# Decoder kernel on one Trainium2 core: inverse norms of q and k by one elementwise power on GpSimd

## The chip, the cores and the metric

The kernel runs on one core of a Trainium2 chip. The metric is the device time of the whole program in microseconds, as the median of several runs. A core has five engines that run their own instruction streams and meet at semaphores: TensorE (PE; its weight loads are listed as PEld), VectorE (DVE), ScalarE (ACT), GpSimd (POOL) and SyncE (SP, which here only issues transfers). The times of instructions come from one execution that the hardware profiler recorded.

## What is computed

A post-norm decoder layer on 16 sequences of 256 tokens of width 128: self-attention with 16 heads of width 64 (with two null keys per head, ALiBi and a causal mask), cross-attention to 64 context tokens, and a grouped linear feed-forward, each followed by a residual sum and a layer norm without scale. The part that matters here is the normalisation of the queries and keys of each head to length one:

```python
def _l2norm(t):
    return t / jnp.maximum(jnp.linalg.norm(t, axis=-1, keepdims=True), 1e-12)
...
q = _l2norm(q) * q_scale
k = _l2norm(k) * k_scale
sim = jnp.einsum('bhid,bhjd->bhij', q, k) * ATTN_SCALE
```

## The kernel before

The tokens of a sequence lie on the 128 partitions, in two tiles t = 0 and 1 of 128 tokens. One iteration i of `schedule` works on one sequence, and it is a software pipeline written out by hand: it holds the self-attention of sequence i, the cross-attention and feed-forward of sequence i-1 (flag c), the projections, norms and transposes of q and k of sequence i+1 (flag a), and the first layer norm of sequence i+2 (flag d). Odd iterations also load and merge one group of feed-forward weights (flag w). Each engine executes its list in the order in which it is written; nothing is reordered. There are 16 iterations, of which 15 (i = 0 to 14) have flag a and so contain the code that changes.

The inverse norms of sequence n = i+1 pass through these steps, for each tile t:

- `square_qk` (ACT, L1291) squares the q half and the k half of `qk[t]` into `sq`; `sum_squares` (DVE, L957) reduces each half to 16 sums in `ssq`, and `floor_squares` (DVE, L963) applies the floor 1e-24 in place and raises `ssq_ready`. `ssq[:, t, :]` is 128 x 32.
- `qk_seed` (ACT, through `rsqrt_seed`, L1245 and L1247) makes a first value by Ln and Exp, scaled by `SEED_SCALE`, into `lnq` and `seedq`, and raises `qkseed_ready`.
- `norms` (DVE, through `newton`, L857, L859, L861) waits for it, does one Newton step with `newt` as scratch, writes `rn` and raises `rn_ready`.
- `norm_qk` (POOL, L1510) waits for `rn_ready` and multiplies q and then k in place by `rn`, two instructions of 128 x 1024.
- `turn_qk` (PE, L548) transposes q and k; `copy_qT` (DVE, L994) and `copy_kT` (ACT, L1310) take them from PSUM. `null_scores` (DVE, L972, L976, L978) also waits for `rn_ready` of both tiles.

On DVE the order after the fourth cross-attention shift is: `sum_squares(i+1, 0, 0)`, a copy `copy_pT` (L1028), `sum_squares(i+1, 0, 1)`, `floor_squares(0)`, cross denominators 0 (L1066, L1068), `copy_pT(i, 8)`, cross denominators 1, `norms(i+1, 0)`, `copy_pT(i, 10)`, both `sum_squares(i+1, 1, ...)`, `floor_squares(1)`, `add_y(i, 1)` (L1034), `ln2_begin` (L847, L850, L853), `norms(i+1, 1)`, `ln2_end` (L857 to L870, which raises `x1_ready`), `ln1_begin(i+2)`, `null_scores(i+1)`, `copy_v` (L989), `add_y2` (L1073) and then the four copies of qT, between parts of the third and the first layer norm. On POOL it is `norm_probs` (L1519), `spread_context` (L1539, L1543), `norm_cross(i-1)` (L1526, two instructions of 128 x 1024), `norm_qk(i+1, 0)`, a wait for `x1_ready`, `norm_qk(i+1, 1)`, `x1_plus_bias`, `x2_plus_bias`:

```python
if a:
    norm_qk(i + 1, 0)
    pool.wait_ge(x1_ready, i + 1)
    norm_qk(i + 1, 1)
```

On ACT, `qk_seed(i+1, 0)` stands ahead of `copy_pT(i, 9)` (L1334), and `qk_seed(i+1, 1)` between the first two copies `copy_xpT` (L1367), which are followed by the seed of the second layer norm. PE weighs the values (`weigh_values`, L600) with each `pT` as soon as its copy is there.

Of the kernel before, what the change touches and what calls it, by code (L numbers as in the profile page):

```python
# [34 lines left out]
ALU = mybir.AluOpType  # L35
# [3 lines left out]
P = 128  # L39
NB, SEQ = 16, 256  # L40
NT = SEQ // P
# [72 lines left out]
def program(nc, x, ctxT, gamma, w_q, w_kv, wqT, wvT, wout, nk, nvT, q_scale, k_scale,  # L114
            xwq, xwk, xwv, xbq, xbk, xbv, xwoT, xbo, w1b, w2T, b2, ident_in, dist_in, nullbias_in,
            hmask_in, hmask2_in, out):
    with ExitStack() as ctx:
# [49 lines left out]
        ssq = sb("ssq", [P, NT, 2 * H])  # L167
        lnq = sb("lnq", [P, NT, 2 * H])
        seedq = sb("seedq", [P, NT, 2 * H])
        newt = sb("newt", [P, NT, 2 * H])  # L170
        rn = sb("rn", [P, NT, 2 * H])
# [138 lines left out]
        qk_squared = sem("qk_squared")  # L310
        qkseed_ready = sem("qkseed_ready")
        nullraw_copied = sem("nullraw_copied")
# [520 lines left out]
        def _(dve):  # L833
# [43 lines left out]
            def scale_rows():  # L877


                dve.wait_ge(s_loaded, 16 * 4)  # L880
                dve.scalar_tensor_tensor(out=kscale[:], in0=qks2[:, 0:1], scalar=-ATTN_SCALE * SEED_SCALE,
                                         in1=qks2[:, 1:2], op0=ALU.mult, op1=ALU.mult).then_inc(kscale_ready, 1)
# [10 lines left out]
            def null_squares():  # L893
                dve.wait_ge(n_loaded, 16 * 3)
                steps.mark(dve.tensor_tensor(nksq, nkrow[:, 0:DH], nkrow[:, 0:DH], ALU.mult))
                steps.mark(dve.scalar_tensor_tensor(out=nksc[:, 0:DH], in0=nksc[:, 0:DH],
                                                    scalar=-ATTN_SCALE * SEED_SCALE, in1=nksc[:, DH:2 * DH],
                                                    op0=ALU.mult, op1=ALU.mult))
# [62 lines left out]
            def floor_squares(t):  # L961
                steps.wait(dve)
                dve.tensor_scalar(ssq[:, t, :], ssq[:, t, :], 1e-24, None, ALU.max).then_inc(ssq_ready, 1)  # L963

            def norms(n, t):
                dve.wait_ge(qkseed_ready, NT * n + t + 1)
                newton(seedq[:, t, :], ssq[:, t, :], newt[:, t, :], rn[:, t, :], 0.5 * SEED_SCALE).then_inc(rn_ready, 1)

# [125 lines left out]


            ln1_begin(0)
            ln1_end(0)
# [14 lines left out]
            split_m(1)  # L1112
            norms(0, 0)
            sum_squares(0, 1, 0)
# [3 lines left out]
            split_m(2)  # L1118
            norms(0, 1)
            split_m(3)  # L1120
# [14 lines left out]
            def iteration(i, w, g):  # L1135
# [44 lines left out]
                if c:  # L1180
                    cross_denominators(i - 1, 1)
                if a:
                    norms(i + 1, 0)
                copy_pT(i, 10)
# [5 lines left out]
                ln2_begin(i)  # L1190
                if a:
                    norms(i + 1, 1)
                ln2_end(i)
# [45 lines left out]
        def _(act):  # L1239
# [52 lines left out]

            def qk_seed(n, t):
                act.wait_ge(ssq_ready, NT * n + t + 1)
                rsqrt_seed(ssq[:, t, :], lnq[:, t, :], seedq[:, t, :], SEED_SCALE).then_inc(qkseed_ready, 1)

            def copy_nullraw(n):
# [86 lines left out]
            copy_nkT()  # L1384
            qk_seed(0, 0)
            square_qk(0, 1, 0)
            square_qk(0, 1, 1)
            qk_seed(0, 1)
            copy_nullraw(0)
# [10 lines left out]
            def iteration(i, w, g):  # L1400
# [41 lines left out]
                if a:  # L1442
                    square_qk(i + 1, 1, 0)
                    square_qk(i + 1, 1, 1)
                if a:
                    qk_seed(i + 1, 0)
                copy_pT(i, 9)
# [4 lines left out]
                if c:  # L1452
                    copy_xpT(i - 1, 0)
                if a:
                    qk_seed(i + 1, 1)
                if c:
# [48 lines left out]
        def _(pool):  # L1505
            def norm_qk(n, t):
                pool.wait_ge(rn_ready, NT * n + t + 1)
                for k in range(2):
                    v = qk[t][:, HD * k:HD * (k + 1)].rearrange("p (h d) -> p h d", d=DH)
                    pool.tensor_tensor(v, v, rn[:, t, H * k:H * (k + 1)].unsqueeze(2).broadcast_to([P, H, DH]),  # L1510
                                       ALU.mult).then_inc(qk_normed, 1)
# [145 lines left out]
```

## Time and profile before

| what | value |
|---|---|
| time, median of 3 runs | 1008.93 us (1008.55 to 1009.18) |
| time of the profiled execution | 1014.34 us |
| its span, first to last instruction | 1012.2 us |
| mean granted TensorE clock | 0.969 of full speed |
| PE / DVE / ACT / POOL busy | 84% / 79% / 65% / 42% of the span |
| POOL multiplication of q or k, 128 x 1024 | 1913 ns each, 64 of them |

The busy shares are means over the span; a matmul's busy time is modelled. The idle time of an engine matters only where what it does next is on the path that sets the end, so the sections below read the order of events within an iteration.

### The profile page before, as it was taken

Reading aid. Unit: us, or ns where it says so; the run is one execution under the profiler, and the core shown is the slowest. Engines: PE = TensorE matmul, PEld = TensorE weight load, DVE = VectorE, ACT = ScalarE, POOL = GpSimd, SP = SyncE. Lnnn points to the kernel's source line nnn. Section 1 sums busy time; section 2 is a strip of 40 time slices with the busy share of each in tenths; the row PEclk is TensorE's granted clock in tenths of the full one; section 3 lists DMA queues with packets and bytes.
Section 4 is the critical chain, followed back from the end, with each engine's and each line's share of the span. In section 5 each row is a group of like instructions: output and inputs, shape, how many; then the busy total and the mean of one; then the engine's idle time right before and its main releaser. Section 6 shows DMA issues by size and latency. Waiting matters only on the chain.

```text
span 1012.2 us, 18717 instructions
## 1 busy us (share of the span) xinstructions
PE 849.9 (84%) x6181; PEld 663.4 (66%) x6181; DVE 802.7 (79%) x2564; ACT 660.7 (65%) x1938; POOL 425.7 (42%) x356
## 2 busy tenths in 40 slices
PE   6898888888888898888889889888888888888774
PEld 5667666765766676576767657666765766676552
DVE  6665779788888978898897888788787988888545
ACT  4475767757685766767676675767667576766532
POOL 0244162543616253361635346173534617253431
PEclk9799999999999999999999999999999999999795
DMA  6000000000100000000100001000100001000000
GB/s 189 6 1 6 6 27 7 6 12 6 28 12 6 6 13 26 6 6 12 27 6 7 11 6 28 11 6 7 27 11 7 6 12 27 1 6 6 6 1 10
DMA packets 26414, 15.56 MB, mean 15 GB/s; under 512 B 4304, under 2 KB 25552, under 8 KB 26320
## 3 DMA queue, kind: packets, MB, share of 16 engines
q1 hardware_dynamic: 26320, 14.38, 5.0%
q8 instruction: 50, 0.82, 0.3%
q14 instruction: 44, 0.36, 0.1%
HBM read 12.27 MB, written 2.10 MB: 14 GB/s over the span
## 4 chain that ended last, share of the span: by engine, by line
PE 45%; DVE 25%; ACT 18%; issue 6%; POOL 4%; DMA 2%; DVEq 0%; ACTq 0%; POOLq 0%
PE psY L600 12%; ACT pr L1319 9%; PE psS L566 6%; PE psT L586 5%; PE psS L636 4%; ACT sq L1291 3%; POOL pr L1519 3%; PE psJ L441 3%; PE psS L548 3%; PE psJ L443 2%; PE psJ L442 2%; DVE xp L1061 2%; DVE xmax L1059 2%; DVE ssq L957 2%; ACT xpT L1367 2%
## 5 line engine op out<-in xcount | busy, mean ns | idle before, releaser
L1519 POOL TENSOR_TENSOR pr<-pr,rden 128x512 f32<-128x512 f32 x192 | 192.9, 1040 | 379.2 <-ACT pr L1319 195.8
L600 PE MATMUL psY<-val,pT 128*128 128x128 f32 x1536 | 206.5, 281 | 31.3 <-ACT pT L1334 23.7
L1319 ACT ACTIVATE pr<-pr,nmin 128x256 f32<-128x256 f32 (+1 forms) x512 | 225.3, 443 | 10.8 <-DVE nmin L1004 10.2
L600 PEld LDWEIGHTS psY<-val,pT 128*128 128x128 f32 x1536 | 186.6, 193 | 41.8 <-issue 22.2
L1004 DVE CUSTOM_DVE_ANT_0 pr<-psS,alibi,nullmin 128x256 f32<-128x256 f32 (+1 forms) x512 | 183.7, 414 | 26.4 <-PE psS L566 24.4
L1510 POOL TENSOR_TENSOR qk<-qk,rn 128x1024 f32<-128x1024 f32 x64 | 121.1, 1913 | 88.8 <-DVE x L870 50.2
L586 PE MATMUL psT<-ident,pr 128*128 128x128 f32 x768 | 116.9, 279 | 20.2 <-POOL pr L1519 20.2
L566 PE MATMUL psS<-kT,qT 64*128 64x256 f32 (+1 forms) x1024 | 111.7, 346 | 19.3 <-DVE nmin L1004 12.9
L586 PEld LDWEIGHTS psT<-ident,pr 128*128 128x128 f32 x768 | 88.9, 143 | 39.9 <-POOL pr L1519 32.7
L566 PEld LDWEIGHTS psS<-kT,qT 64*128 64x128 f32 x1024 | 78.2, 189 | 48.5 <-DVE nmin L1004 19.4
L1319 ACT ACTIVATION_READ_ACCUMULATOR pr<-pr,nmin 128x1 f32 x512 | 96.6, 189 | 0.0
L1304 ACT ACTIVATE val<-psJ 128x512 f32<-128x512 f32 x112 | 66.5, 594 | 25.6 <-PE psJ L443 25.1
L1059 DVE TENSOR_REDUCE xmax<-psS 128x8 f32<-128x512 f32 x64 | 43.9, 686 | 49.1 <-PE psS L636 49.1
L1334 ACT ACTIVATE pT<-psT 128x512 f32<-128x512 f32 x112 | 65.4, 585 | 26.3 <-PE psT L586 26.1
L957 DVE TENSOR_REDUCE ssq<-sq 128x16 f32<-128x1024 f32 x64 | 76.3, 1211 | 7.3 <-ACT sq L1291 5.9
L1283 ACT ACTIVATE qk<-psJ 128x512 f32<-128x512 f32 x80 | 47.5, 594 | 51.5 <-PE psJ L443 50.0
L441 PE MATMUL psJ<-wqk_hi,xnT_hi 128*128 128x512 f32 x128 | 61.9, 484 | 19.8 <-DVE xnT_lo L951 19.2
L1526 POOL TENSOR_TENSOR xp<-xp,xrden 128x1024 f32<-128x1024 f32 x32 | 60.9, 1902 | 29.2 <-DVE xrden L1068 28.5
L1367 ACT ACTIVATE xpT<-psT 128x512 f32<-128x512 f32 x64 | 37.7, 592 | 53.8 <-PE psT L660 53.7
L1028 DVE COPY pT<-psT 128x512 f32<-128x512 f32 x80 | 54.2, 677 | 21.6 <-PE psT L586 21.6
L548 PE MATMUL psS<-ident,qk 128*128 128x128 f32 x512 | 68.6, 278 | 2.3 <-DVE qT L994 2.3
L441 PEld LDWEIGHTS psJ<-wqk_hi,xnT_hi 128*128 128x128 f32 x128 | 24.9, 195 | 65.1 <-issue 31.5
(138 smaller groups left out, 1663.5 us busy)
## 6 DMA issues: line engine op xcount, KB each, us to landing
w1s<-w1b SPq DMA_DIRECT2D x8, 258.0 KB, 2.9
xin<-x SPq DMA_DIRECT2D x16, 128.0 KB, 2.1
xres<-x SPq DMA_DIRECT2D x16, 128.0 KB, 2.1
w2s<-w2T SPq DMA_DIRECT2D x8, 256.0 KB, 3.2
out<-x SPq DMA_DIRECT2D x16, 128.0 KB, 1.8
pr<-w_q SPq DMA_DIRECT2D x1, 512.0 KB, 3.8
pr<-w_kv SPq DMA_DIRECT2D x1, 512.0 KB, 5.0
pr<-wvT SPq DMA_DIRECT2D x1, 512.0 KB, 4.5
```

The costliest lines, as they stand in the source:

```text
L441: pe.matmul(dst, hi, whi, start=True, stop=False)
L548: mm = pe.transpose(psS[isk][:, P * j:P * (j + 1)], qk[t][:, col:col + P], ident[:])
L566: mm = pe.matmul(psS[score_bank(t, c)][:, keys * j:keys * (j + 1)], qT[r, h // 2, P * t:P * (t + 1)], kT[r, h // 2, 0:keys], start=True, s ...
L586: mm = pe.transpose(psT[c % 2][:, P * j:P * (j + 1)], pr[t][:, h, P * kt:P * (kt + 1)], ident[:])
L600: mm = pe.matmul(psY[t], pT[c % 4][:, P * j:P * (j + 1)], val[:, kt, P * h:P * (h + 1)], start=(blk == 0), stop=False)
L957: steps.mark(dve.tensor_reduce(ssq[:, t, H * half:H * (half + 1)], sq[:, HD * half:HD * (half + 1)].rearrange("p (h d) -> p h d", d=DH), A ...
L1004: dve.tensor_tensor_reduce(pr[t][:, h, :], psS[score_bank(t, c)][:, keys * j:keys * (j + 1)], alibi[:, h, SEQ - keys:SEQ], 1.0, nullmin[:, ...
L1304: act.activation(val[:, c // 4, 512 * (c % 4):512 * (c % 4) + 512], psJ[c % 2][:], ACT.Copy).then_inc(v_copied_act, 1)
L1319: act.activation(pr[t][:, h, :], pr[t][:, h, :], ACT.Exp, bias=nmin[:, t, h:h + 1], scale=-1.0, accum_out=dparts[:, t, h, 0:1]).then_inc(e ...
L1334: act.activation(pT[c % 4][:], psT[c % 2][:], ACT.Copy).then_inc(pT_copied_act, 1)
L1510: pool.tensor_tensor(v, v, rn[:, t, H * k:H * (k + 1)].unsqueeze(2).broadcast_to([P, H, DH]), ALU.mult).then_inc(qk_normed, 1)
L1519: pool.tensor_tensor(pr[t][:, hs, :], pr[t][:, hs, :], rden[:, t, hs].unsqueeze(2).broadcast_to([P, heads, P * (t + 1)]), ALU.mult).then_i ...
```

## The change

`qk_seed` and `norms` go, and with them `lnq`, `seedq`, `newt` and the semaphore `qkseed_ready`. `norm_qk` on POOL now begins by waiting for `ssq_ready`, raises `ssq` elementwise to the power of a tile `minus_half` filled with -0.5, writes `rn` and raises `rn_ready`, and then waits for its own `rn_ready`. DVE fills `minus_half` once at the start. For t = 1 the power stands behind POOL's wait for `x1_ready`, since it is part of `norm_qk`. As `rn` is no longer scaled down by the root of `SEED_SCALE`, the constant factors of `kscale` and of the null keys change. `null_scores` still waits for `rn_ready`, now raised by POOL.

```diff
--- before.py
+++ after.py
@@ -165,9 +165,7 @@
         qk = [sb(f"qk{t}", [P, 2 * HD]) for t in range(NT)]
         sq = sb("sq", [P, 2 * HD])
         ssq = sb("ssq", [P, NT, 2 * H])
-        lnq = sb("lnq", [P, NT, 2 * H])
-        seedq = sb("seedq", [P, NT, 2 * H])
-        newt = sb("newt", [P, NT, 2 * H])
+        minus_half = sb("minus_half", [P, 2 * H])
         rn = sb("rn", [P, NT, 2 * H])
         nullraw = sb("nullraw", [P, NT, NN])
         nullmul = sb("nullmul", [P, NT, NN])
@@ -308,7 +306,7 @@
         kvx_copied = sem("kvx_copied")
         seed_ready = {n: sem(f"{n}_seed_ready") for n in LN}
         qk_squared = sem("qk_squared")
-        qkseed_ready = sem("qkseed_ready")
+        minus_half_ready = sem("minus_half_ready")
         nullraw_copied = sem("nullraw_copied")
         kT_copied = sem("kT_copied")
         qk_copied_act = sem("qk_copied_act")
@@ -878,7 +876,7 @@
 
 
                 dve.wait_ge(s_loaded, 16 * 4)
-                dve.scalar_tensor_tensor(out=kscale[:], in0=qks2[:, 0:1], scalar=-ATTN_SCALE * SEED_SCALE,
+                dve.scalar_tensor_tensor(out=kscale[:], in0=qks2[:, 0:1], scalar=-ATTN_SCALE,
                                          in1=qks2[:, 1:2], op0=ALU.mult, op1=ALU.mult).then_inc(kscale_ready, 1)
 
             def split_wqk(c):
@@ -894,7 +892,7 @@
                 dve.wait_ge(n_loaded, 16 * 3)
                 steps.mark(dve.tensor_tensor(nksq, nkrow[:, 0:DH], nkrow[:, 0:DH], ALU.mult))
                 steps.mark(dve.scalar_tensor_tensor(out=nksc[:, 0:DH], in0=nksc[:, 0:DH],
-                                                    scalar=-ATTN_SCALE * SEED_SCALE, in1=nksc[:, DH:2 * DH],
+                                                    scalar=-ATTN_SCALE * math.sqrt(SEED_SCALE), in1=nksc[:, DH:2 * DH],
                                                     op0=ALU.mult, op1=ALU.mult))
                 steps.wait(dve)
                 steps.mark(dve.tensor_reduce(nkst[:, 0:1], nksq, AX.X, ALU.add))
@@ -961,10 +959,6 @@
             def floor_squares(t):
                 steps.wait(dve)
                 dve.tensor_scalar(ssq[:, t, :], ssq[:, t, :], 1e-24, None, ALU.max).then_inc(ssq_ready, 1)
-
-            def norms(n, t):
-                dve.wait_ge(qkseed_ready, NT * n + t + 1)
-                newton(seedq[:, t, :], ssq[:, t, :], newt[:, t, :], rn[:, t, :], 0.5 * SEED_SCALE).then_inc(rn_ready, 1)
 
             def null_scores(n):
                 dve.wait_ge(nullraw_copied, n + 1)
@@ -1093,6 +1087,7 @@
                 ln_end("ln4", r3, x3, (0, 1), b + 1).then_inc(x3_ready, 1)
 
 
+            dve.memset(minus_half[:], -0.5).then_inc(minus_half_ready, 1)
             ln1_begin(0)
             ln1_end(0)
             split_wqk(0)
@@ -1110,13 +1105,11 @@
             sum_squares(0, 0, 1)
             floor_squares(0)
             split_m(1)
-            norms(0, 0)
             sum_squares(0, 1, 0)
             split_wn()
             sum_squares(0, 1, 1)
             floor_squares(1)
             split_m(2)
-            norms(0, 1)
             split_m(3)
             copy_null_v()
             scale_rows()
@@ -1179,8 +1172,6 @@
                 copy_pT(i, 8)
                 if c:
                     cross_denominators(i - 1, 1)
-                if a:
-                    norms(i + 1, 0)
                 copy_pT(i, 10)
                 if a:
                     sum_squares(i + 1, 1, 0)
@@ -1188,8 +1179,6 @@
                     floor_squares(1)
                 add_y(i, 1)
                 ln2_begin(i)
-                if a:
-                    norms(i + 1, 1)
                 ln2_end(i)
                 if d:
                     ln1_begin(i + 2)
@@ -1290,10 +1279,6 @@
                 col = slice(HD * half, HD * (half + 1))
                 act.activation(sq[:, col], qk[t][:, col], ACT.Square).then_inc(qk_squared, 1)
 
-            def qk_seed(n, t):
-                act.wait_ge(ssq_ready, NT * n + t + 1)
-                rsqrt_seed(ssq[:, t, :], lnq[:, t, :], seedq[:, t, :], SEED_SCALE).then_inc(qkseed_ready, 1)
-
             def copy_nullraw(n):
                 act.wait_ge(nullraw_ready, n + 1)
                 act.activation(nullraw[:].rearrange("p t n -> p (t n)"), psJ[0][:, 0:NT * NN],
@@ -1382,10 +1367,8 @@
             square_qk(0, 0, 1)
             copy_qk(0, 7)
             copy_nkT()
-            qk_seed(0, 0)
             square_qk(0, 1, 0)
             square_qk(0, 1, 1)
-            qk_seed(0, 1)
             copy_nullraw(0)
             make_alibi(range(8, H))
             copy_v(0, 0)
@@ -1442,8 +1425,6 @@
                 if a:
                     square_qk(i + 1, 1, 0)
                     square_qk(i + 1, 1, 1)
-                if a:
-                    qk_seed(i + 1, 0)
                 copy_pT(i, 9)
                 if w:
                     copy_w12(g)
@@ -1451,8 +1432,6 @@
                 copy_pT(i, 11)
                 if c:
                     copy_xpT(i - 1, 0)
-                if a:
-                    qk_seed(i + 1, 1)
                 if c:
                     copy_xpT(i - 1, 1)
                 ln_seed("ln2", (0, 1), i + 1)
@@ -1504,6 +1483,11 @@
         @block.gpsimd
         def _(pool):
             def norm_qk(n, t):
+
+                pool.wait_ge(ssq_ready, NT * n + t + 1)
+                if n == 0 and t == 0:
+                    pool.wait_ge(minus_half_ready, 1)
+                pool.tensor_tensor(rn[:, t, :], ssq[:, t, :], minus_half[:], ALU.pow).then_inc(rn_ready, 1)
                 pool.wait_ge(rn_ready, NT * n + t + 1)
                 for k in range(2):
                     v = qk[t][:, HD * k:HD * (k + 1)].rearrange("p (h d) -> p h d", d=DH)
```

## Rows read from the trace of the kernel before

**Rows 1.** Page: busy shares of the engines, and the chain that ended last.

```profile
PE 849.9 (84%) x6181; PEld 663.4 (66%) x6181; DVE 802.7 (79%) x2564; ACT 660.7 (65%) x1938; POOL 425.7 (42%) x356
...
PE 45%; DVE 25%; ACT 18%; issue 6%; POOL 4%; DMA 2%; DVEq 0%; ACTq 0%; POOLq 0%
```

**Rows 2.** Groups of instructions by line: names, shapes, count | busy us, mean ns | idle before.

```profile
L1510 POOL TENSOR_TENSOR qk<-qk,rn 128x1024 f32<-128x1024 f32 x64 | 121.1, 1913 | 88.8 <-DVE x L870 50.2 <-DVE rn L861 38.6
...
L976 DVE TENSOR_TENSOR nullneg<-nullmul,nullbias 128x64 f32<-128x64 f32 x16 | 27.4, 1715 | 0.6
...
L859 DVE SCALAR_TENSOR_TENSOR newt<-newt,ssq 128x32 f32<-128x32 f32 x32 | 18.2, 569 | 1.1
...
L1543 POOL TENSOR_TENSOR vexp<-xwide,vx 128x256 f32<-128x256 f32 x16 | 11.7, 728 | 0.0
...
L857 DVE TENSOR_TENSOR newt<-seedq 128x32 f32<-128x32 f32 x32 | 8.1, 254 | 12.0 <-ACT seedq L1247 11.1
...
L1247 ACT ACTIVATE seedq<-lnq 128x32 f32<-128x32 f32 x32 | 7.4, 230 | 1.0
L1245 ACT ACTIVATE lnq<-ssq 128x32 f32<-128x32 f32 x32 | 7.1, 221 | 6.5 <-DVE ssq L963 6.5
...
L861 DVE SCALAR_TENSOR_TENSOR rn<-newt,seedq 128x32 f32<-128x32 f32 x32 | 6.1, 192 | 1.1
```

**Rows 3.** Timeline of POOL, even iteration, then odd: start us, duration us.

```profile
435.62 3.85 POOL L1526 TENSOR_TENSOR xp<-xp,xrden 128x1024 f32<-128x1024 f32 x2 [1.52 <-DVE xrden L1068]
439.83 3.76 POOL L1510 TENSOR_TENSOR qk<-qk,rn 128x1024 f32<-128x1024 f32 x2 [0.35 <-DVE rn L861]
446.68 3.81 POOL L1510 TENSOR_TENSOR qk<-qk,rn 128x1024 f32<-128x1024 f32 x2 [3.09 <-DVE x L870]
...
494.02 3.86 POOL L1526 TENSOR_TENSOR xp<-xp,xrden 128x1024 f32<-128x1024 f32 x2 [1.53 <-DVE xrden L1068]
498.45 3.76 POOL L1510 TENSOR_TENSOR qk<-qk,rn 128x1024 f32<-128x1024 f32 x2 [0.58 <-DVE rn L861]
505.74 3.81 POOL L1510 TENSOR_TENSOR qk<-qk,rn 128x1024 f32<-128x1024 f32 x2 [3.52 <-DVE x L870]
```

**Rows 4.** Timeline of DVE in the even iteration.

```profile
437.61 1.92 DVE L859 SCALAR_TENSOR_TENSOR newt<-newt,ssq 128x32 f32<-128x32 f32 x1
...
442.64 0.99 DVE L963 TENSOR_SCALAR ssq<-ssq 128x32 f32<-128x32 f32 x1
...
444.73 0.17 DVE L853 TENSOR_SCALAR ln_ve<-ln_mv 128x2 f32<-128x2 f32 x1
...
447.38 1.23 DVE L853 TENSOR_SCALAR ln_ve<-ln_mv 128x2 f32<-128x2 f32 x1
448.52 0.21 DVE L972 TENSOR_TENSOR nullmul<-nullraw,rn 128x64 f32<-128x64 f32 x1
448.76 1.81 DVE L976 TENSOR_TENSOR nullneg<-nullmul,nullbias 128x64 f32<-128x64 f32 x1
450.61 0.22 DVE L978 TENSOR_REDUCE nullmin<-nullneg 128x32 f32<-128x64 f32 x1
```

**Rows 5.** Timeline of DVE in the odd iteration.

```profile
497.40 0.53 DVE L857 TENSOR_TENSOR newt<-seedq 128x32 f32<-128x32 f32 x1 [1.50 <-ACT seedq L1247]
...
501.26 0.99 DVE L963 TENSOR_SCALAR ssq<-ssq 128x32 f32<-128x32 f32 x1
...
504.47 0.16 DVE L857 TENSOR_TENSOR ln_nw<-ln_sd 128x2 f32<-128x2 f32 x1 [0.17 <-ACT ln_sd L1247]
...
509.67 0.22 DVE L978 TENSOR_REDUCE nullmin<-nullneg 128x32 f32<-128x64 f32 x1
```

**Rows 6.** Timeline of PE in the even iteration.

```profile
440.40 2.05 PE L600 MATMUL psY<-val,pT 128*128 128x128 f32 x16 [1.07 <-DVE pT L1028]
...
454.31 1.03 PE L548 MATMUL psS<-ident,qk 128*128 128x128 f32 x8
```

**Rows 7.** Timeline of PE in the odd iteration.

```profile
497.91 1.16 PE L600 MATMUL psY<-val,pT 128*128 128x128 f32 x8 [0.50 <-ACT pT L1334]
```

## The prediction, made before the changed kernel ran

> **What bounds the kernel now.** I read the page first: PE is busiest and has the largest share of the chain that ended last, but DVE has a quarter of it [rows 1], and all 15 changed places lie in the same part of an iteration, so the average says little. The groups of instructions gave the cost of what goes and what is nearest to what comes [rows 2]. The timelines of POOL, DVE and PE gave the order in one even iteration, from 435 to 460 us, and one odd, from 494 to 517 us [rows 3 to 7]. The steady part repeats: POOL's second pair of multiplications starts at 446.68 and at 505.74, 59.06 us apart [rows 3].
>
> Three things are to be seen. First, from the cross denominators to the first score of the next iteration DVE has almost no idle time, so what shortens its list there shortens the iteration, until PE becomes the later one. Second, some DVE instructions take far longer than their work. The second Newton instruction took 1.92 us at 437.61 and ended at 439.53, just as POOL's multiplication of xp ended (439.47); the floor took 0.99 us at 442.64 and ended at 443.63, with POOL's pair ending at 443.59; the small L853 took 1.23 us at 447.38 where it had taken 0.17 at 444.73 with POOL idle; and L976 took 1.81 us at 448.76 and ended at 450.57, with POOL's pair ending at 450.49 [rows 3, 4]. L978, of similar size, takes 0.22 us. L976 averages 1715 ns over 16, so this happens in every iteration but the first [rows 2]. So a DVE instruction that reads two tensors in SBUF, or a tensor-scalar one, stands still until about 0.15 us before the end of the POOL instruction that runs. Between the two multiplications of a pair there is a short opening: L853 got through at 448.58 and L972 started at 448.52, while L976 at 448.76 came too late [rows 3, 4]. Third, behind `x1_ready` (446.59) the end of `null_scores` is therefore set by POOL, not by DVE's own work: L978 ends at 450.83, 0.34 us behind POOL's second pair [rows 3, 4].
>
> **The change, part by part.** Let C be the time of the power on POOL, 128 x 32.
>
> *C itself.* The trace has no power. POOL's multiplication takes 728 ns for 256 elements per partition and 1913 ns for 1024 [rows 2]: 1.54 ns an element, 0.33 us fixed, so 0.38 us for 32. That is the lower bound. The nearest thing to an upper one: the power replaces five elementwise steps (L1245, L1247, L857, L859, L861), and five POOL passes at 0.38 are 1.9 us. I take the middle, 1.2 us, and keep both ends; nothing in the trace excludes more, which is a rival.
>
> *Removed from DVE, tile 0.* Even: from 437.42 to 439.75 (three instructions, 1.7 us of it standing behind POOL). The copy of pT that follows is what PE waited for, 1.07 us idle before 440.40 [rows 6], so the values are weighed 1.07 us earlier and `add_y(i, 1)` can be too. Odd: 1.50 us of waiting for the seed, then 0.53 + 0.19 + 0.19 [rows 2, 5]; but PE there idled only 0.50 us, for ACT [rows 7], whose two seed instructions (0.23 + 0.22 with overlap) go: 0.39 us on PE.
>
> *Removed from DVE and ACT, tile 1.* The three DVE instructions (0.6 us) lay in the time in which ACT made the layer-norm seed, so in the even iteration they give nothing. On ACT the 0.45 us between the two first copies of xpT goes, and PE waited for the second: another 0.4 us on PE's side. In the odd iteration the layer-norm seed comes out of ACT earlier as well (L857 at 504.47, 0.94 us behind L853's end; 0.5 would do) [rows 5].
>
> *Added on POOL, tile 0.* `ssq_ready` is long there when `norm_cross` ends, so the power starts at 439.50 and the pair, by its 3.76 us, ends at 439.50 + C + 0.08 + 3.76 = 444.54 (before 443.59), the 0.08 being how long after DVE's `rn` POOL began [rows 3]. DVE's L853, freed of its predecessors by some 0.9 us, now meets this pair and goes through at 444.40, ending at 444.57 instead of 444.90. So `x1_ready` comes only 0.33 us earlier. Odd: the pair ends at 497.91 + 1.2 + 3.84 = 502.95, and L853 comes free just behind it; `x1_ready` is 0.77 us earlier, by the removed ACT work.
>
> *Added on POOL, tile 1.* The power waits behind `x1_ready`, and all the rest with it. Even: it runs from 446.35 to 447.55. L853 stands behind it until 447.40, `nullmul` (L972) starts on `rn_ready`, the pair at 447.63. Who comes first decides much. DVE starts some 0.04 us after a semaphore, POOL 0.08 after `rn` [rows 3], so I let `nullmul` through. L976 then stands only behind the first multiplication (1.9 us), not the second as before: it ends at 449.62 and L978 at 449.88, against 450.83. Gain 0.95 us. Odd: L978 ends at 508.5 against 509.89, 1.37 us, but PE's side is only 0.39 + 0.45 = 0.84 us earlier, and `add_y2` needs it. Gain 0.84. What is late next in the even iteration is still DVE, with the copies of qT behind it.
>
> *Transposes.* POOL's pair of tile 1 ends at 451.5 in the even iteration; PE turns that tile at 454.31 [rows 6], 0.95 us earlier then, so 1.9 us of cover remain; without them the lateness would be PE's directly. `x1_plus_bias` and `x2_plus_bias` stand behind the pair on POOL and have the same cover. The last two instructions removed in the prologue (DVE 2 x 0.6 us) lie beside PE's merging of weights, and the memset of `minus_half` is one small instruction ahead of the first layer norm: I count both as nothing, 0.3 us at most without the cover.
>
> [...]
>
> *The sum.* 8 even iterations, the first of them without cross-attention and counted as nothing, and 7 odd: 7 x 0.95 + 7 x 0.84 = 12.5 us. The profiled execution took 1014.34 us (span 1012.2 and 2.1 around it), so 1001.8; it lies 0.54% above the median of the runs, so against that: 1008.93 - 12.5 = 996.4 us.
>
> The same working for other C: at 0.4, L853 misses the power, the pair's second multiplication again holds L976, and 0.65 and 0.3 us are left: 6.6 us, 1002. At 1.95 the pair of tile 0 holds up DVE's layer norm in both kinds of iteration: 0.13 and 0.17 us, 1007. Own range of this case 993 to 1005.
>
> **Rivals.**
>
> *POOL gets the port first* (slower). If the pair starts before `nullmul`, DVE stands behind both multiplications as it does now, and all of C is added behind `x1_ready`. At 1.2 us: even +1.28 - 0.33, odd +1.28 - 0.77: 7 x 0.95 + 7 x 0.51 = 10 us, 1019. At 1.9 us some 25 us, 1034; even at about 0.7 us. For it: POOL's next instruction may not need the semaphore's full way. Against it: the 0.04 and 0.08 us.
>
> *A long power* (slower). From C = 2.0 on nothing is gained even with `nullmul` let through. At 3 us POOL's pair of tile 0 ends at 446.34, so the second layer norm stands behind it and `x1_ready` is 0.85 us later; `null_scores` ends 2.0 us later, in the odd iteration 1.35: 7 x 2.0 + 7 x 1.35 = 23 us, 1032. [...] Against it: no row. [...]
>
> *The gain and the cost cancel*, C from 1.8 to 2.1 us with `nullmul` through: 1007 to 1011.
>
> *A quick power*, C below 0.7 us: 3 to 7 us gained, about 1002.
>
> **How the numbers follow.** The forecast case 0.38, quick power 0.05, cancel 0.09, POOL first 0.18, long power 0.30. That is 0.43 faster by over 0.2% (about what a measurement of this kernel can tell from no change), 0.09 same, 0.48 slower. The likeliest single case gives 996.4 us. The range goes from 992 to 1040 us; it leaves out a power of more than some 3.3 us and the worst of the port's case, together under 2 in 10.
>
> **What would show it.** Right: POOL's 128 x 32 instruction at about 1.2 us, 32 of them; L976 still near 1.7 us but ending with POOL's first multiplication; PE's 1.07 us before L600 gone; the distance between even iterations down from the present one by 0.9 us. Wrong: L972 itself long (POOL came first), DVE idle before L972 for POOL's `rn`, L853 long ahead of `x1_ready`, or a power over 2 us.

## The result, and the profile after

The changed kernel takes 1154.47 us (1153.08 to 1157.04), the kernel before 1008.74 us in the runs beside it: a ratio of 1.145, interval 1.142 to 1.147. It is 146 us slower, 9.7 us for each of the 15 iterations that contain the change. The forecast was 996.4 us and the range ended at 1040.

The page of the changed kernel: busy shares, the chain that ended last by engine and then by line, and groups of instructions (count | busy us, mean ns | idle before, and what ended it).

```profile
PE 881.1 (76%) x6181; PEld 688.4 (60%) x6181; DVE 807.7 (70%) x2469; ACT 651.3 (56%) x1874; POOL 597.4 (52%) x388
...
PE 38%; DVE 21%; POOL 20%; ACT 15%; issue 5%; DMA 1%; DVEq 0%; ACTq 0%; POOLq 0%
POOL rn L1490 11%; PE psY L598 10%; ACT pr L1304 8%; PE psS L546 6%; PE psS L564 5%; PE psT L584 4%; PE psS L634 3%; ACT sq L1280 3%; POOL qk L1494 3%; POOL pr L1503 3%; POOL xp L1510 3%; PE psJ L439 3%; DVE nullmul L966 3%; DVE nullneg L970 2%; DVE xp L1055 2%
...
L1490 POOL TENSOR_TENSOR rn<-ssq,minus_half 128x32 f32<-128x32 f32 x32 | 173.8, 5432 | 32.7 <-DVE ssq L961 24.4
L546 PE MATMUL psS<-ident,qk 128*128 128x128 f32 x512 | 92.5, 341 | 125.0 <-DVE qT L988 121.2
...
L966 DVE TENSOR_TENSOR nullmul<-nullraw,rn 128x64 f32<-128x64 f32 x16 | 31.2, 1953 | 91.5 <-POOL rn L1490 91.5
```

The power takes 5432 ns where I had put 1.2 us, and POOL, 4% of the chain before [rows 1], is 20% of it, with the power alone at 11%. The pair of multiplications costs what it did. DVE's `nullmul` (L966) now takes 1953 ns and waits another 91.5 us in all for POOL, and PE sat idle 121 us in front of the transposes of q and k for DVE's copies of qT.

One even iteration, POOL. These rows answer to the first three of [rows 3].

```profile
491.56 3.85 POOL L1510 TENSOR_TENSOR xp<-xp,xrden 128x1024 f32<-128x1024 f32 x2 [1.53 <-DVE xrden L1062]
495.38 5.44 POOL L1490 TENSOR_TENSOR rn<-ssq,minus_half 128x32 f32<-128x32 f32 x1
500.89 3.76 POOL L1494 TENSOR_TENSOR qk<-qk,rn 128x1024 f32<-128x1024 f32 x2
504.61 5.43 POOL L1490 TENSOR_TENSOR rn<-ssq,minus_half 128x32 f32<-128x32 f32 x1
510.12 3.76 POOL L1494 TENSOR_TENSOR qk<-qk,rn 128x1024 f32<-128x1024 f32 x2
```

From the end of `norm_cross` (495.41) to the end of the second pair (513.88) it is 18.5 us; before it was 11.0 (439.47 to 450.49) [rows 3]. POOL has no gap left here: the power of tile 1 starts as the pair of tile 0 ends, long after `x1_ready`. The odd iteration differs in one thing. There two instructions of the second layer norm meet POOL's pair of tile 0 (568.82 to 572.58), stand for 3 us behind it, and so make `x1_ready` late; POOL waits 0.93 us for it:

```profile
569.18 1.56 DVE L855 TENSOR_TENSOR ln_nw<-ln_sd 128x2 f32<-128x2 f32 x1 [0.66 <-ACT ln_sd L1236]
570.78 1.82 DVE L857 SCALAR_TENSOR_TENSOR ln_nw<-ln_nw,ln_ve 128x2 f32<-128x2 f32 x1
...
573.51 5.43 POOL L1490 TENSOR_TENSOR rn<-ssq,minus_half 128x32 f32<-128x32 f32 x1 [0.93 <-DVE x L868]
```

DVE in the same even iteration; these rows answer to [rows 4].

```profile
496.84 0.18 DVE L961 TENSOR_SCALAR ssq<-ssq 128x32 f32<-128x32 f32 x1
...
499.74 0.16 DVE L855 TENSOR_TENSOR ln_nw<-ln_sd 128x2 f32<-128x2 f32 x1 [0.66 <-ACT ln_sd L1236]
...
510.14 1.96 DVE L966 TENSOR_TENSOR nullmul<-nullraw,rn 128x64 f32<-128x64 f32 x1 [7.33 <-POOL rn L1490]
512.13 1.82 DVE L970 TENSOR_TENSOR nullneg<-nullmul,nullbias 128x64 f32<-128x64 f32 x1
...
514.85 0.41 DVE L1067 TENSOR_TENSOR r<-psS,x1b 128x256 f32<-128x256 f32 x1
...
524.78 0.35 DVE L998 CUSTOM_DVE_ANT_0 pr<-psS,alibi,nullmin 128x128 f32<-128x128 f32 x1
```

Three readings. The floor at 496.84 takes 0.18 us, and three more DVE instructions at 499.74 to 500.3 take 0.16 each, all of them inside the power (495.38 to 500.82). So the power, unlike the multiplications, does not make DVE stand. (Where this text says that one engine has the port, it means no more than what the rows show: DVE's L855, L857, L966 and L970 stand while POOL multiplies and take 1.6 to 2.0 us each.) Then DVE is idle 7.33 us for `rn`. And when the power ends at 510.04, POOL starts its pair at 510.12 and DVE its `nullmul` at 510.14: POOL is first, `nullmul` stands behind the first multiplication and L970 behind the second.

PE, same iteration: the transposes of the first halves of q and k of tile 0, and of their second halves.

```profile
505.60 1.04 PE L546 MATMUL psS<-ident,qk 128*128 128x128 f32 x8
...
515.92 1.97 PE L546 MATMUL psS<-ident,qk 128*128 128x128 f32 x8 [8.58 <-DVE qT L988]
```

PE waits 8.58 us because `copy_qT` stands on DVE behind `null_scores`. Eight transposes behind it take 1.97 us instead of 1.04. The table by stretches shows why. A row has the stretch and its length in us, then busy us and instructions of PE, PEld, DVE, ACT and POOL, then the granted clock, DMA share and GB/s:

```profile
495.00:507.00 12.00, 10.69 (x97) 8.48 (x94) 6.02 (x19) 6.13 (x16) 11.92 (x5) 1.00 0.04 11
507.00:516.00 9.00, 0.42 (x3) 0.08 (x2) 5.75 (x8) 0.96 (x2) 7.39 (x4) 0.69 0.00 0
516.00:518.50 2.50, 2.50 (x10) 2.35 (x11) 1.99 (x10) 0.98 (x3) 0.13 (x1) 0.50 0.00 0
518.50:520.50 2.00, 2.00 (x10) 1.75 (x9) 0.80 (x3) 0.71 (x2) 0.73 (x1) 0.50 0.02 4
520.50:524.00 3.50, 3.21 (x28) 2.76 (x27) 2.67 (x10) 2.25 (x4) 0.00 (x0) 0.98 0.13 37
```

While PE works, up to 507.00, the clock is at full level (1.00). In the stretch in which PE is idle it averages 0.69. For the first 4.5 us of PE's work after that it is at half (0.50), and from 520.50 on at full level again (0.98). Two parts of the iteration show both costs, the longer chain and the lower clock. From the start of L1526 (now L1510) to `add_y2` (L1073, now L1067) it was 15.85 us in the even iteration (435.62 to 451.47) and is 23.29; from there to the first score 7.84 (to 459.31), now 9.93. That is 7.4 and 2.1 us; the odd iteration gives 7.7 and 1.7. Times 15 it is 142 us, and the span grew by 141.7 between the two profiled executions (the medians lie 146 apart).

### The profile page after: what moved, and what is told of

Its sections match the earlier page's. It is cut to its first block, busy times and chain, and to the rows that moved or that the text cites. A ratio compares the mean times of both kernels' runs of the same rounds, so it can differ in the third digit from the quotient of the medians.

```text
span 1153.9 us, 18591 instructions
## 1 busy us (share of the span) xinstructions
PE 881.1 (76%) x6181; PEld 688.4 (60%) x6181; DVE 807.7 (70%) x2469; ACT 651.3 (56%) x1874; POOL 597.4 (52%) x388
## 4 chain that ended last, share of the span: by engine, by line
PE 38%; DVE 21%; POOL 20%; ACT 15%; issue 5%; DMA 1%; DVEq 0%; ACTq 0%; POOLq 0%
POOL rn L1490 11%; PE psY L598 10%; ACT pr L1304 8%; PE psS L546 6%; PE psS L564 5%; PE psT L584 4%; PE psS L634 3%; ACT sq L1280 3%; POOL qk L1494 3%; POOL pr L1503 3%; POOL xp L1510 3%; PE psJ L439 3%; DVE nullmul L966 3%; DVE nullneg L970 2%; DVE xp L1055 2%
## 5 line engine op out<-in xcount | busy, mean ns | idle before, releaser
L598 PEld LDWEIGHTS psY<-val,pT 128*128 128x128 f32 x1536 | 187.2, 193 | 30.7 <-issue 22.2
L1490 POOL TENSOR_TENSOR rn<-ssq,minus_half 128x32 f32<-128x32 f32 x32 | 173.8, 5432 | 32.7 <-DVE ssq L961 24.4
L546 PE MATMUL psS<-ident,qk 128*128 128x128 f32 x512 | 92.5, 341 | 125.0 <-DVE qT L988 121.2
L546 PEld LDWEIGHTS psS<-ident,qk 128*128 128x128 f32 x512 | 80.2, 181 | 137.8 <-DVE qT L988 127.8
L1234 ACT ACTIVATE ln_lv<-ln_ve 128x2 f32<-128x2 f32 x64 | 12.9, 202 | 150.9 <-DVE ln_ve L851 150.9
L966 DVE TENSOR_TENSOR nullmul<-nullraw,rn 128x64 f32<-128x64 f32 x16 | 31.2, 1953 | 91.5 <-POOL rn L1490 91.5
```

Source lines behind the costliest of these rows:

```text
L546: mm = pe.transpose(psS[isk][:, P * j:P * (j + 1)], qk[t][:, col:col + P], ident[:])
L598: mm = pe.matmul(psY[t], pT[c % 4][:, P * j:P * (j + 1)], val[:, kt, P * h:P * (h + 1)], start=(blk == 0), stop=False)
L966: steps.mark(dve.tensor_tensor(nullmul[:].rearrange("p t (h n) -> p t h n", n=NULLS), nullraw[:].rearrange("p t (h n) -> p t h n", n=NULLS ...
L1490: pool.tensor_tensor(rn[:, t, :], ssq[:, t, :], minus_half[:], ALU.pow).then_inc(rn_ready, 1)
```

## The experiments

Open were the power's length, its place, DVE's wait and the race for the port, that is, which of POOL's pair and `nullmul` comes first when a power ends. Apart from all that it was open what the removal was worth.

**Sizes of the power.** In the kernel before, in the prologue:

```diff
+for op, parts, width in ((ALU.pow, P, 1), (ALU.pow, P, 2), (ALU.pow, P, 8), (ALU.pow, P, 16), (ALU.pow, 32, 32),
+                         (ALU.pow, P, 32), (ALU.mult, P, 1), (ALU.mult, P, 32), (ALU.mult, P, 128)):
+    pool.tensor_tensor(pout[0:parts, 0:width], pin[0:parts, 0:width], pex[0:parts, 0:width],
+                       op).then_inc(probe_out, 1)
...
```

> The kernel before with nine instructions added on POOL in the prologue, where it is idle, each waited for: powers of 128 x 1, 2, 8, 16, 32 x 32 and 128 x 32 on constant data, then multiplications of 128 x 1, 32 and 128. If the power is paid by the element, 128 x 32 takes 5.4 us as in the changed kernel, 128 x 16 about 2.9 and 128 x 1 about 0.5 us. If it is a fixed cost of the call (code that is fetched each time), all take about 5 us, the multiplications after it 0.4. If it is paid by the partition, 32 x 32 is a quarter of 128 x 32.

This kernel ran once, in 1006.4 us; only its rows on POOL are used. Groups of instructions on POOL, one row for each shape (power and multiplication share the rows of 128 x 32 and 128 x 1):

```profile
L1571 POOL TENSOR_TENSOR pout<-pin,pex 128x32 f32<-128x32 f32 x2 | 5.7, 2840 | 0.2
L1571 POOL TENSOR_TENSOR pout<-pin,pex 32x32 f32<-32x32 f32 x1 | 5.4, 5417 | 0.1
L1571 POOL TENSOR_TENSOR pout<-pin,pex 128x16 f32<-128x16 f32 x1 | 2.9, 2898 | 0.1
L1571 POOL TENSOR_TENSOR pout<-pin,pex 128x8 f32<-128x8 f32 x1 | 1.6, 1635 | 0.1
L1571 POOL TENSOR_TENSOR pout<-pin,pex 128x1 f32<-128x1 f32 x2 | 0.8, 375 | 0.9 <-DVE pex L1102 0.8
L1571 POOL TENSOR_TENSOR pout<-pin,pex 128x2 f32<-128x2 f32 x1 | 0.7, 708 | 0.1
L1571 POOL TENSOR_TENSOR pout<-pin,pex 128x128 f32<-128x128 f32 x1 | 0.5, 455 | 0.1
```

8 columns take 1635 ns and 16 take 2898: 158 ns a column and 0.37 us fixed. By these, 2 columns would take 0.69 us (708 ns measured) and 32 columns 5.42 (5.43 in the changed kernel). The 32 x 32 row takes 5417, where 128 x 32 takes 5431 in the changed kernel: the other 96 partitions cost next to nothing. The row of 128 x 32 holds a power and a multiplication, 2 x 2840 = 5.68 us; less 5.43 for the power, the multiplication takes 0.25 us, not the 0.38 that I drew from larger ones. Per column the power costs some 75 times what the multiplication does ((455 - 250) / 96 = 2.1 ns).

**A multiplication in the power's place.**

```diff
-pool.tensor_tensor(rn[:, t, :], ssq[:, t, :], minus_half[:], ALU.pow).then_inc(rn_ready, 1)
+pool.tensor_tensor(rn[:, t, :], ssq[:, t, :], minus_half[:], ALU.mult).then_inc(rn_ready, 1)
```

> The changed kernel with a multiplication of the same shape where the power stands, so that the inverse norms are not made (ssq times -0.5 takes their place) and all else, the waits too, is as it is. If the length of the power is the cause of the slowdown, POOL's 128 x 32 instruction takes about 0.4 us here and the time falls to the level of the kernel before or a little under it, 1002 to 1010 us. If the cause is the hand-over (POOL waits for its own semaphore, DVE's nullmul waits for POOL and finds the port taken), at least 2 us an iteration stay, 1035 us or more. If it is a port that GpSimd holds while it computes, the time also falls, but DVE instructions in the shade of the power should be seen standing in the changed kernel's trace, and they are not.

998.46 us, ratio 0.989 (0.987 to 0.992). POOL's timeline, and `nullmul` with its shortest, median and longest time:

```profile
442.31 0.25 POOL L1490 TENSOR_TENSOR rn<-ssq,minus_half 128x32 f32<-128x32 f32 x1 [1.81 <-DVE x L868]
442.64 3.81 POOL L1494 TENSOR_TENSOR qk<-qk,rn 128x1024 f32<-128x1024 f32 x2
```

```profile
L966 DVE TENSOR_TENSOR nullmul<-nullraw,rn x16: 211/213/1956, 38.8 to 906.5; 128x64 f32<-128x64 f32 x16
```

The same instructions, waits and hand-overs with a short operation are 1.1% faster than before, below the 1002 to 1010 us that I expected. `nullmul` takes 213 ns in the median: the layer norm's L851 is ahead of it in DVE's list and stands until the opening between the two multiplications (1.56 us, to 444.57), as before, and `nullmul` gets through right behind it. So there is no race here, since DVE is late for it. All of the 146 us, and 11 more, come with the length of the power and what hangs on it, the race too.

**Five columns of the power.** The changed kernel with a power of about the length that I had assumed:

```diff
-pool.tensor_tensor(rn[:, t, :], ssq[:, t, :], minus_half[:], ALU.pow).then_inc(rn_ready, 1)
+pool.tensor_tensor(rn[:, t, 0:5], ssq[:, t, 0:5], minus_half[:, 0:5], ALU.pow).then_inc(rn_ready, 1)
```

> The changed kernel with the power taken of the first 5 of 32 columns only; the other columns of rn stay at 1. By the sizes measured before (0.37 us and 0.158 us a column) it takes 1.16 us, which is the length that my prediction assumed. My sum for that length said 996 us if DVE's nullmul gets ahead of the pair, and 1019 us if POOL does. In the changed kernel POOL was ahead every time, so I expect 1010 to 1022 us. If the race is not worth anything, the time lies on a line between 998.5 us at 0.25 us and 1154.5 us at 5.43 us: 1026 us.

1023.78 us, ratio 1.013 (1.011 to 1.016), just outside my 1010 to 1022. POOL, and DVE beside it:

```profile
448.59 1.17 POOL L1491 TENSOR_TENSOR rn<-ssq,minus_half 128x5 f32<-128x5 f32 x1 [1.80 <-DVE x L868]
449.84 3.77 POOL L1495 TENSOR_TENSOR qk<-qk,rn 128x1024 f32<-128x1024 f32 x2
```

```profile
449.86 1.96 DVE L966 TENSOR_TENSOR nullmul<-nullraw,rn 128x64 f32<-128x64 f32 x1 [0.40 <-POOL rn L1491]
```

With 1.17 us POOL's pair starts at 449.84 and `nullmul` at 449.86: it stands behind the first multiplication, and L970 behind the second. So POOL comes first at this length too, which is the rival priced at 1019. That is read from the rows; the time alone does not show it, for 1023.8 lies nearer to the 1026 us of the straight line, which gives the race no worth. No run has this length with `nullmul` let through. If the race is worth what it is worth at full length (25 us, shown below), the forecast's case would give 999 us, an estimate.

**The power of tile 1 ahead of the wait for x1_ready.**

```diff
-norm_qk(i + 1, 0)
-pool.wait_ge(x1_ready, i + 1)
+power(i + 1, 0)
+norm_qk(i + 1, 0)
+power(i + 1, 1)
+pool.wait_ge(x1_ready, i + 1)
 norm_qk(i + 1, 1)
```

> The changed kernel with the power of tile 1 ahead of POOL's wait for x1_ready instead of behind it; nothing is left out. If the place behind x1_ready is the cause, 5.4 us an iteration come back, 81 us, and the time is near 1073 us. If the length on POOL is the cause, POOL has no gap there anyway (it waited 0.93 us for x1 in every second iteration and not at all in the others), and at most 0.93 x 8 = 7 us come back: 1147 to 1155 us.

1117.52 us, ratio 1.107 (1.105 to 1.108). Neither expectation: 37 us came back, not 81 and not 7. The trace showed `nullmul` at 226 ns in the median instead of 1955, and POOL's pair starting 0.14 us behind the power instead of 0.08. Place and race had both changed, and two more kernels were made to separate them.

**One more wait, placed last.**

```diff
 pool.wait_ge(rn_ready, NT * n + t + 1)
+if t == 1:
+    pool.wait_ge(ssq_ready, NT * n + t + 1)
```

> The changed kernel with one more wait on POOL between the power of tile 1 and its pair of multiplications, for ssq_ready, which is long there; nothing is left out. It changes no work and no order. If what the early power won (37 us) was the race, because there two waits stood between power and pair, then POOL starts the pair about 0.14 us behind the power instead of 0.08, nullmul goes through, and the time is 1118 to 1127 us. If the early power won by its place, nothing changes: 1154 us.

1155.69 us, ratio 1.144 (1.141 to 1.146): nothing. On POOL the pair starts 0.07 us behind the power, so the edit did not make the gap that it was meant to make, and it says nothing about the race.

```profile
504.54 5.43 POOL L1490 TENSOR_TENSOR rn<-ssq,minus_half 128x32 f32<-128x32 f32 x1
510.04 3.76 POOL L1496 TENSOR_TENSOR qk<-qk,rn 128x1024 f32<-128x1024 f32 x2
```

**The same wait as in the early power, with the power in its old place.**

```diff
+if t == 1 and n > 0:
+    pool.wait_ge(x1_ready, n)
 pool.wait_ge(rn_ready, NT * n + t + 1)
```

> The changed kernel with a second wait for x1_ready, long there, on POOL between the power of tile 1 and the wait for its own rn_ready; nothing is left out. The kernel with the early power has this order of waits, POOL started the pair 0.14 us behind the power, DVE's nullmul came first and took 0.23 us instead of 1.95. The wait for ssq_ready placed last did not do this (0.07 us, 1155.7 us). If the early power won by the race, the gap is 0.14 us here, nullmul takes 0.23 us, and the time is 1117 to 1128 us with the power in its old place. If it won by the place, 1154 us.

1129.09 us, ratio 1.119 (1.118 to 1.121), a microsecond above what I gave.

POOL and DVE; `nullmul` starts 0.04 us ahead of the pair, where it was 0.02 us behind it:

```profile
492.66 5.43 POOL L1490 TENSOR_TENSOR rn<-ssq,minus_half 128x32 f32<-128x32 f32 x1
498.23 1.94 POOL L1496 TENSOR_TENSOR qk<-qk,rn 128x1024 f32<-128x1024 f32 x1
...
498.19 0.23 DVE L966 TENSOR_TENSOR nullmul<-nullraw,rn 128x64 f32<-128x64 f32 x1 [7.33 <-POOL rn L1490]
```

```profile
L966 DVE TENSOR_TENSOR nullmul<-nullraw,rn x16: 224/226/1925, 37.6 to 1030.7; 128x64 f32<-128x64 f32 x16
```

The pair's 498.23 is 0.14 us behind the power's end at 498.09, `nullmul`'s 498.19 is 0.10 behind it, and `nullmul` takes 226 ns in the median. A wait that does nothing, put in front of the other one, gives back 25 us: 1.7 us in each of 15 iterations, the time that `nullmul` stood. The other 12 us of the early power are, by difference, its place.

**null_scores moved behind the copies of qT.**

```diff
-if a:
-    null_scores(i + 1)
 ...
     copy_qT(i + 1, 3)
+    null_scores(i + 1)
```

> The changed kernel with null_scores(i+1) on DVE moved behind the last copy of qT; nothing is left out. In the changed kernel PE idled 8.6 us an iteration for the first copy of qT, which stands on DVE behind null_scores and its wait for the power. If POOL's chain of two powers and two pairs is what sets the iteration, the transposes of tile 0 move into that idle time and only those of tile 1 wait for the pair: 4 to 6 us an iteration come back, and with PE kept at work its clock too, 1065 to 1095 us, still far above the kernel before. If DVE's wait alone is the cause, nearly all comes back: below 1020 us. If PE's transposes did not wait for DVE really, nothing changes.

1091.26 us, ratio 1.080 (1.078 to 1.082). 63 us come back, 4.2 an iteration, and the mean granted clock goes from 0.919 to 0.939. PE's waits (us in total, times, longest) now name POOL itself:

```profile
PE psS L546 <- POOL qk L1493: 59.7, 32, 3.2
```

**The powers for nobody.** The kernel before, with both powers added on POOL and their result not used:

```diff
+pool.wait_ge(ssq_ready, NT * n + t + 1)
...
+pool.tensor_tensor(pout[:], ssq[:, t, :], pex[:], ALU.pow).then_inc(pout_ready, 1)
+pool.wait_ge(pout_ready, NT * n + t + 1)
 pool.wait_ge(rn_ready, NT * n + t + 1)
```

> The kernel before with both powers added on POOL in the same places but written to a tile that nobody reads; the seed and the Newton step stay and give rn. Nothing is left out. It adds POOL's time alone, without DVE's wait for the power. If POOL's time is what counts, the pairs end as in the changed kernel and the time is near that with null_scores moved, 1070 to 1110 us, and above the kernel before by at least 60 us. If the changed kernel is slow because DVE waits for GpSimd's result, this one stays within 20 us of the kernel before.

1095.91 us, ratio 1.085 (1.081 to 1.089).

```profile
481.77 5.43 POOL L1515 TENSOR_TENSOR pout<-ssq,pex 128x32 f32<-128x32 f32 x1 [0.93 <-DVE x L874]
487.28 3.78 POOL L1520 TENSOR_TENSOR qk<-qk,rn 128x1024 f32<-128x1024 f32 x2
...
482.82 0.23 DVE L980 TENSOR_TENSOR nullneg<-nullmul,nullbias 128x64 f32<-128x64 f32 x1
```

POOL's occupation alone costs 87 us, though nobody waits for what it computes. This kernel keeps the seed and the Newton step, and the one with `null_scores` moved does not; still both lie within 5 us of each other. So the sizes are rough: some 85 us are POOL's chain in front of the transposes, with a share of the lower clock in them (0.949 here), and the rest of the 146 is what DVE's wait holds up, the race and more of the clock. No run parts these three. The last row adds to what was read of the port: L980, of 128 x 64 and with two tensors read, takes 0.23 us in the middle of a power, where its like stood 1.81 us behind a multiplication [rows 4].

**Tile 0 alone by the power.** The kernel before, `SEED_SCALE` at 1:

```diff
-pool.wait_ge(rn_ready, NT * n + t + 1)
+if t == 0:
+    pool.wait_ge(ssq_ready, NT * n + t + 1)
...
+    pool.tensor_tensor(rn[:, t, :], ssq[:, t, :], minus_half[:], ALU.pow).then_inc(rp_ready, 1)
+    pool.wait_ge(rp_ready, n + 1)
+else:
+    pool.wait_ge(rn_ready, n + 1)
```

> The kernel before with tile 0 alone going by the power on POOL; tile 1 keeps seed and Newton step, so DVE's null_scores waits for no power that is late. SEED_SCALE is 1 so that both tiles have one scale. Nothing is left out. One power lies on POOL between norm_cross and the first pair, which then ends 5.1 us later, and POOL had 3.1 to 3.5 us free there. If POOL's chain is the cause, about 2 to 3 us an iteration stay and the time is 1035 to 1055 us. If each power costs what half of the two did, 1082 us. If only the wait in null_scores costs, 1009 us or less.

1031.93 us, ratio 1.022 (1.020 to 1.024), 23 us or 1.5 an iteration, less than I gave. In one iteration POOL runs the power and all four multiplications without a gap (rows 1 and 2); in the other it still waits 1.23 us for x1.

```profile
446.34 5.44 POOL L1520 TENSOR_TENSOR rn<-ssq,minus_half 128x32 f32<-128x32 f32 x1
451.86 7.55 POOL L1526 TENSOR_TENSOR qk<-qk,rn 128x1024 f32<-128x1024 f32 x4
...
515.32 3.82 POOL L1526 TENSOR_TENSOR qk<-qk,rn 128x1024 f32<-128x1024 f32 x2 [1.23 <-DVE x L873]
```

One power costs 23 of the 146 us. That fits the gap of some 3 us that POOL had there [rows 3]: 5.4 us less 3 leave about 2, and the removal for tile 0 gives some back. The second falls on a chain with no gap left, behind which DVE's wait and the race come in as well; its 123 us are a difference, no run has it alone.

**The removal alone.** The kernel before with ScalarE's seed put straight into `rn` and the Newton step taken out:

```diff
-rsqrt_seed(ssq[:, t, :], lnq[:, t, :], seedq[:, t, :], SEED_SCALE).then_inc(qkseed_ready, 1)
+rsqrt_seed(ssq[:, t, :], lnq[:, t, :], rn[:, t, :], SEED_SCALE).then_inc(rn_ready, 1)
```

> The kernel before with the Newton step of q and k left out: ScalarE's seed goes straight into rn, so the inverse norms are less accurate. It prices the removal on DVE alone, with POOL as before. By my sum for the removal PE no longer waits 1.07 us in the even iterations, the layer norm of tile sums starts about 1 us earlier and GpSimd's second pair with it: 0.5 to 1.0 us an iteration, 994 to 1002 us. If null_scores is set by GpSimd's multiplications whatever DVE does, nothing is gained: 1007 to 1010 us.

1000.05 us, ratio 0.991 (0.988 to 0.993): 9.8 us or 0.65 an iteration, in the lower part of the 0.5 to 1.0 that I gave. DVE's copy of pT now waits for PE, and L976 still stands behind POOL (1.81 us):

```profile
431.54 0.69 DVE L1028 COPY pT<-psT 128x512 f32<-128x512 f32 x1 [0.42 <-PE psT L586]
...
441.15 1.81 DVE L976 TENSOR_TENSOR nullneg<-nullmul,nullbias 128x64 f32<-128x64 f32 x1
```

**POOL's second pair held back until null_scores is through.** The kernel before:

```diff
-                steps.mark(dve.tensor_reduce(nullmin[:], ...))
-                steps.wait(dve)
+                dve.tensor_reduce(nullmin[:], ...).then_inc(null_done, 1)
+                dve.wait_ge(null_done, n + 1)
...
-                    pool.wait_ge(x1_ready, i + 1)
+                    pool.wait_ge(null_done, i + 2)
```

> The kernel before, with POOL's pair of tile 1 held until DVE has done null_scores(i+1) (a semaphore of its own) instead of until x1_ready; nothing is left out. DVE stands about 1.1 us (L853) and 1.6 us (nullneg) an iteration behind this pair in the kernel before, both of which go. If DVE is what sets this part, up to 2.7 us an iteration come back, 970 to 985 us. If PE's side is as late as DVE's, as the ends of L680 and L1073 suggest, 0.2 to 0.7 us: 998 to 1006 us. If the transposes of tile 1 now wait for the pair, it is slower than before.

1004.62 us, ratio 0.996 (0.994 to 0.997). L976 (here L977) takes 224 ns every time, and POOL's pair waits for it instead:

```profile
L977 DVE TENSOR_TENSOR nullneg<-nullmul,nullbias x16: 224/224/226, 35.6 to 907.5; 128x64 f32<-128x64 f32 x16
...
  POOL qk L1511: 73.4, 15
```

DVE stands 2.7 us an iteration less and the kernel gains 0.3: PE's side was nearly as late as DVE's. What DVE no longer stands it now mostly waits for PE (us in total, times, longest):

```profile
DVE val L990 <- PE psJ L444: 34.0, 15, 3.2
```

It is a small gain, but this kernel leaves nothing out and beats both the kernel before and the changed one.

**Both together**, the pair held back and the seed alone:

> The same holding back of the pair together with the Newton step left out (ScalarE's seed alone, less accurate). The Newton step's removal gave 1000 us, with PE about 1 us an iteration earlier and null_scores again behind the pair. If both sides were late together, the two add up: 980 to 992 us. If the removal had already taken what the holding can give, 998 to 1002 us.

997.77 us, ratio 0.989 (0.988 to 0.991), the lowest median of all; it leaves out the Newton step. Of the two gains (9.8 and 4.6 us) 11.4 are left together. Neither the 3 us that are missing nor the lead over the seed alone (0.991, 0.988 to 0.993) is clear of noise.

## Why the prediction was wrong

- **The step that failed** is the first term of the sum, "C itself": 1.2 us, with 1.9 us as upper end, from five replaced steps at one POOL pass each. It measured 5.43 us. The number of steps that the power replaces on other engines said nothing of its length on POOL; I had written that nothing in the trace excluded more, and still let the range end at 3.3 us. The case itself was there: the long power, from C = 2.0 on, at a chance of 0.30. Its working for 3 us gave 1032. With 5.43 in place of C and POOL first at the port, the same working leads to within a few tenths of the rows: POOL's second pair would end at 439.5 + 2 x (5.43 + 0.08 + 3.76) = 458.0 in the even iteration and L978 0.34 behind it, 7.5 us later than the 450.83 of before, an estimate; the rows up to `add_y2` show 7.4. So the chain was right, and what it lacked was the length of the power, the order at the port and the clock.
- **Who gets the port first** was the second wrong choice. At the length that I assumed, POOL's pair starts first; with the five columns it did, all 15 times that `nullmul` waited for the power, and the time was 1023.8 us where the rival had 1019 and the forecast 996. The 0.04 and 0.08 us were right for what they came from: DVE's L855 starts 0.04 behind ACT's `ln_sd` (499.70 to 499.74), and POOL's pair started 0.08 behind DVE's `rn` (439.75 to 439.83). But DVE's `nullmul` starts 0.10 behind POOL's power (510.04 to 510.14). Both together were needed for the forecast, and neither held.
- **The power does not block DVE.** I let L853 stand behind the power of tile 1 as behind a multiplication. None of those in the rows does: 0.16 to 0.23 us each inside a power. What this did to the sums for long powers no run shows; it was not what made the forecast too low.
- **The lower clock** had no place in any case: 1.7 to 2.1 us an iteration, behind PE's idle 8.6 us. It is read from one even and one odd iteration.
- **The removal** was priced at about 0.9 us an iteration less what comes back. The seed alone gives 0.65, and the multiplication in the power's place 0.76 (1009.81 - 998.46 = 11.4 us over 15), with its own 0.25 us in it. PE's 1.07 us of idle before L600 is gone, as said.
- **The cover of the transposes** was 1.9 us with C at 1.2, and the working expected PE to be late directly once it was used up. The changed kernel goes another way. POOL's pair of tile 1 ends at 513.88 and PE turns tile 1 only at 518.97, 5.1 us later, because it has first waited for DVE's copy of tile 0, behind `null_scores`. So the lateness reaches PE through DVE's wait for the power. That is the path that the prediction's sums took too, `null_scores` late and the copies of qT behind it, and DVE idle before `nullmul` was among its signs of being wrong (7.33 us seen). PE waits for POOL itself in earnest only with `null_scores` moved last (59.7 us).
- **What a long power does to the second layer norm** was right: in the odd iteration the layer norm stands behind POOL's pair of tile 0 and `x1_ready` is late by it.
- **The first power is no later than the others.** All 32 take 5426 to 5442 ns, and the first starts in the prologue at 22.2 us, as the power's own row in the changed kernel shows (shortest, median, longest; first and last start):

```profile
L1490 POOL TENSOR_TENSOR rn<-ssq,minus_half x32: 5426/5431/5442, 22.2 to 1050.8; 128x32 f32<-128x32 f32 x32
```

The first power starts 0.08 us after its input is there: the floor ends at 22.13 us and the power starts at 22.21.

## What to carry to other kernels

An operation that the trace doesn't show is to be measured by itself before anything is built on it, and a range over it must not end where the analogies end: here one probe of nine instructions in an idle prologue would have given 5.4 us, far past the 2 us from which my own working gained nothing. An engine that is idle half the time can still be the only thing between two others, so what counts is its gaps inside the stretch (3 us here, for 10.9 us of new work) and not its share. And where an in-order engine is made to wait for the new result, everything queued behind the wait is late as well; moving the waiting work last gave back 63 of the 146 us.

## What the runs showed of the hardware

- GpSimd's elementwise power, float32, exponent -0.5: 0.37 us and 158 ns for each element per partition (8 take 1635 ns, 16 take 2898), the same for 32 and for 128 partitions (5417 and 5431 ns). Its multiplication of 32 and of 128 elements: 250 and 455 ns, or 0.18 us and 2.1 ns.
- DVE instructions that stand behind a GpSimd multiplication did not stand inside a power: the floor took 0.18 us there and 0.18 in the prologue with GpSimd idle (at 21.95), and L980, which reads two SBUF tensors, 0.23, where its like takes 0.224 with the pair held back. Behind a multiplication of 1.90 us L970 took 1.82 and ended at 513.95, 0.07 us behind it.
- Who comes first behind a power, GpSimd's pair or `nullmul`, was settled by less than 0.1 us: pair 0.08 us behind the power, `nullmul` takes 1.95 us; pair 0.14 us behind it, 0.23 us; 25 us of the total. With two waits on POOL the gap was 0.07 or 0.08 us where the wait for its own power came first (the one more wait, the powers for nobody) and 0.14 where it came last. In both kernels of the second kind the other wait was for `x1_ready`, so the order and that semaphore are not parted. Why the gap differs, no run shows.
